# One pool of eight PSUM banks in place of three pairs and a fixed one, in an attention and feed-forward block on eight cores

**Profile.** One profiled execution on the slowest core, in us unless ns is written; L12 is line 12 of the kernel. 1 busy time (PEld: TensorE's weight loads), 2 busy tenths in 40 slices (PEclk: granted clock), 3 DMA queues, 4 the chain that ended last, 5 costly groups with the idle time before them and its releaser, 6 DMA issues.

```text
span 365.2 us, 6063 instructions; the slowest of 8 cores (350.0 to 365.2 us)
## 1 busy us (share of the span) xinstructions
PE 325.8 (89%) x2329; PEld 182.7 (50%) x2329; DVE 244.7 (67%) x305; ACT 172.6 (47%) x199; POOL 114.5 (31%) x186
## 2 busy tenths in 40 slices
...
GB/s 163 329 188 66 184 122 116 138 205 67 2 118 0 4 3 37 206 195 158 64 120 72 77 29 62 52 59 169 161 36 15 4 22 102 0 21 108 28 0 115
DMA packets 19804, 33.02 MB, mean 90 GB/s; under 512 B 3776, under 2 KB 9472, under 8 KB 19776
## 3 DMA queue, kind: packets, MB, share of 16 engines
...
q10 hardware_dynamic: 512, 0.79, 1.3%
...
## 4 chain that ended last, share of the span: by engine, by line
PE 60%; DVE 13%; DMA 10%; ACT 6%; SPq 4%; POOL 3%; issue 3%; ACTq 0%; DVEq 0%
PE pv L705 15%; DVE pmax L926 9%; PE pair L651 9%; PE pair L681 9%; PE pair L555 7%; PE pair L566 5%; ACT pt L807 5%; DMA sc<-rsum_dram 5%; PE pair L594 4%; DMA qs<-mrow 3%; PE pair L658 3%; PE pair L608 2%; PE pair L595 2%; DVE rmax L936 1%; DMA x<-x_in_dram 1%
## 5 line engine op out<-in xcount | busy, mean ns | idle before, releaser
L926 DVE TENSOR_REDUCE pmax<-pair 128x2 f32<-128x1024 f32 (+3 forms) x160 | 172.9, 1114 | 41.2 <-PE pair L658 20.2
L807 ACT ACTIVATE pt<-pair 128x1024 f32<-128x1024 f32 x144 | 143.6, 1030 | 106.7 <-PE pair L681 105.9
L705 PE MATMUL pv<-pt,v_aug 128*17 128x512 f32 (+3 forms) x768 | 86.7, 545 | 0.8 <-ACT pt L807 0.4
L651 PE MATMUL pair<-ks,qs 48*128 48x512 f32 (+3 forms) x384 | 74.9, 417 | 8.2 <-ACT pt L807 3.7
L681 PE MATMUL pair<-qs,ks 50*128 50x512 f32 (+3 forms) x384 | 70.0, 411 | 9.3 <-DMA qs<-mrow 4.1
L1082 POOL TENSOR_SCALAR_AFFINE_SELECT pt<-pt 128x256 f32<-128x256 f32 (+1 forms) x48 | 23.1, 482 | 146.8 <-ACT pt L807 146.5
L681 PEld LDWEIGHTS pair<-qs,ks 50*128 50x128 f32 x384 | 35.2, 198 | 51.9 <-ACT pt L807 17.7
L651 PEld LDWEIGHTS pair<-ks,qs 48*128 48x128 f32 x384 | 36.6, 197 | 44.4 <-ACT pt L807 13.8
L658 PEld LDWEIGHTS pair<-maskr,identr 64*128 64x128 f32 x384 | 36.2, 199 | 2.1
L658 PE MATMUL pair<-maskr,identr 64*128 64x128 f32 (+1 forms) x384 | 37.1, 271 | 0.0
L1077 POOL TENSOR_SCALAR_AFFINE_SELECT pt<-pt 128x256 f32<-128x256 f32 x64 | 24.4, 408 | 22.9 <-ACT pt L807 22.9
...
## 6 DMA issues: line engine op xcount, KB each, us to landing
...
```

The costliest lines, as they stand in the source:

```text
L651: last = nc.tensor.matmul(bank[:, a, n * w:(n + 1) * w], fr(qs[g][rows, p, i * P:(i + 1) * P]), fr(ks[g][rows, p, key0:key0 + w]), start=( ...
L705: last = nc.tensor.matmul(pv[32 * h:32 * h + VC, half, f:HALF], v_aug[b][:, jj, g * QH + h, :], src[:, a, at:at + HALF - f], start=(j == 0 ...
L807: nc.scalar.activation(pt_of(q, r)[:], bank_of("E", q, r)[:], ACT.Exp, scale=SCORE_SCALE).then_inc(signal["act", "E"], 1)
L926: nc.vector.tensor_reduce(pmax[:, :, pairs[0]:pairs[-1] + 1, i, c], src, AX, ALU.max).then_inc(signal["dve", "MAX"], 1)
```

**Old kernel.**

| | before |
|---|---|
| median of three runs (lowest to highest) | 368.74 us (364.74 to 373.87) |
| the profiled execution's own time | 366.89 us |
| span of its slowest core (core 1) | 365.2 us |
| spans of the eight cores | 350.0 to 365.2 us |
| TensorE matmul, busy | 325.8 us (89%) |
| VectorE, busy | 244.7 us (67%) |
| ScalarE, busy | 172.6 us (47%) |
| GpSimd, busy | 114.5 us (31%) |

**Computes.**

```python
def reference(x, w_qkv, b_qkv, w_out, b_out, base_w, base_b, lora_A, lora_B, router_w, router_b):
    xn = layernorm(x)                                    # x: 16 x 1024 x 256, float32
    # attention
    q, k, v = split(xn @ w_qkv.T + b_qkv)                # 16 heads of 16
    q, k = rope(q), rope(k)                              # even and odd columns are rotated as pairs
    scores = q @ k.T / sqrt(16); scores[above the diagonal] = -inf
    attn = (softmax(scores) @ v) @ w_out.T + b_out
    # feed forward
    gating = bfloat16(softmax(xn @ router_w.T + router_b))   # 8 experts
    mid = xn @ lora_A                                        # rank 8
    ffn = xn @ base_w.T + base_b + 2.0 * einsum('bsr,erd,bse->bsd', mid, lora_B, gating)
    return x + attn + ffn
```

**Patch.** The eight PSUM banks become one tensor. A step takes one bank or two, which need not be neighbours: V, MAX, E, SS and the last out chunk take two, every other step one. PV takes one bank at the first step of each half and keeps it until it has been evacuated, so its banks are in the list too. A step waits for all former holders of its banks. The projection QK of 512 rows, formerly one step for even and odd columns together, becomes two; a feed-forward chunk F and an out chunk O cover 256 rows instead of 512, and a store follows each. The step lists of all five engines and the list of banks are new. The 32 warm-up matmuls are spread over all banks and take over the clearing of the PV pair from VectorE. ScalarE's projection and GpSimd's products, which the lists of before do not call, are dropped.

```diff
-NPAIR = 3
+NBANK = 8
 PT_RING = 6
-WARM_UP = 32
...
 ORDER = {
     "pe": steps("""
...
-    PV.4.5 E.4.13 MAX.5.19 O.0.0 MT.0.6 O.0.1 E.4.14 MAX.6.0-1 E.4.15 MAX.6.2 PV.4.6 MAX.6.3 E.4.16 MAX.6.4 PV.4.7 MAX.6.5 E.4.17 MAX.6.6 PV.4.8 E.5.0
...
-    E.7.9-11 PV.7.4 E.7.12-13 PV.7.5 E.7.14 PV.7.6 E.7.15-16 SS.1.0 E.7.17 PV.7.7-9 SV.1.0 SS.1.1 O.1.1 SV.1.1 O.1.0 LP.1.0
...
+    E.4.12 MAX.5.19 O.0.0 O.0.3 MT.0.6 E.4.13 MAX.6.0-1 E.4.14 MAX.6.2 O.0.2 MAX.6.3 E.4.15 MAX.6.4 PV.4.6 E.4.16 MAX.6.5 E.4.17 PV.4.7 MAX.6.6 E.5.0
+    MAX.6.7 O.0.1 E.5.1 MAX.6.8 E.5.2 PV.4.8 E.5.3 MAX.6.9 PV.4.9 E.5.4 MAX.6.10-11 E.5.5 PV.5.0 MAX.6.12 E.5.6 MAX.6.13 PV.5.1 E.5.7 MAX.6.14 PV.5.2
...
+    E.7.11-12 PV.7.5 E.7.13 SS.1.0 E.7.14-15 PV.7.6 E.7.16-17 PV.7.7 SV.1.0 PV.7.8-9 O.1.2 SS.1.1 O.1.0 SV.1.1 O.1.1 LP.1.0
...
-PAIR = (
-    "012012120102100210210120210120101201012012012012012012010210210210210210210212201020120120120121020120120120102012012012"
...
+BANKS = (
+    "012345670452301457623023450167450167234501674230167523450670132456701367450126745013674501267450136745236701452367045672"
...
-FILLS = [s for s in ORDER["pe"] if s[0] in ("T", "QK", "V", "VB", "GT", "F", "MAX", "MT", "E", "O", "SS")]
-assert len(FILLS) == len(PAIR)
-PAIR_OF = {s: int(PAIR[n]) for n, s in enumerate(FILLS)}
-BEFORE = {s: next((t for t in FILLS[:n][::-1] if PAIR_OF[t] == PAIR_OF[s]), None) for n, s in enumerate(FILLS)}
+def banks_needed(kind, b, idx):
+
+    return 2 if kind in ("V", "MAX", "E", "SS") or (kind, b, idx) == ("O", B - 1, 2) else 1
+
+
+FILLS = [s for s in ORDER["pe"] if s[0] in ("T", "QK", "V", "VB", "GT", "F", "MAX", "MT", "E", "O", "SS") or (s[0] == "PV" and s[2] in PV_FIRST)]
+BANKS_OF, BEFORE = {}, {}
+_held, _at = {}, 0
+for _step in FILLS:
+    BANKS_OF[_step] = sorted(int(BANKS[_at + n]) for n in range(banks_needed(*_step)))
+    _at += len(BANKS_OF[_step])
+    BEFORE[_step] = sorted({_held[n] for n in BANKS_OF[_step] if n in _held})
+    _held.update({n: _step for n in BANKS_OF[_step]})
+assert _at == len(BANKS)
...
-        pair = [ctx.enter_context(nc.psum_tensor(f"pair{n}", [P, 2, HALF], f32)) for n in range(NPAIR)]
-        pv = ctx.enter_context(nc.psum_tensor("pv", [P, 2, HALF], f32))
+        psum = ctx.enter_context(nc.psum_tensor("psum", [P, NBANK, HALF], f32))
...
         def bank_of(kind, b, idx):
-            return pair[PAIR_OF[kind, b, idx]]
+            banks = BANKS_OF[kind, b, idx]
+            if len(banks) == 1:
+                return psum[:, banks[0], :]
+            return psum[:, banks[0]:banks[1] + 1:banks[1] - banks[0], :]
+
+        def values_of(q, half):
+            return bank_of("PV", q, PV_FIRST[half])
...
-            def free_pair(*step):
-                before = BEFORE[step]
-                if before is not None:
-
+            def free_banks(*step):
+                for before in BEFORE[step]:
                     if before[0] == "SS":
                         pe.wait_ge(last_scaled, before[2] + 1)
...
+                    elif before[0] == "PV":
+                        pe.wait_ge(*made("EV", before[1], PV_FIRST.index(before[2])))
                     else:
                         pe.wait_ge(*made(*before))
                 return bank_of(*step)
...
-            def project_qk(b, u):
-                bank = free_pair("QK", b, u)
+            def project_qk(b, n):
+                bank = free_banks("QK", b, n)
+                u, eo = divmod(n, 2)
                 g, half = divmod(u, 2)
...
-                for eo in range(2):
-                    for k in range(KD):
-                        last = nc.tensor.matmul(bank[:, eo, :], wqk[:, k, 2 * g + eo, :], xnT[:, k, half * HALF:(half + 1) * HALF], start=(k == 0), stop=(k == KD - 1))
+                for k in range(KD):
+                    last = nc.tensor.matmul(bank, wqk[:, k, 2 * g + eo, :], xnT[:, k, half * HALF:(half + 1) * HALF], start=(k == 0), stop=(k == KD - 1))
                 last.then_inc(signal["pe", "QK"], 1)
...
-                for n in range(HBLK):
-                    i = HBLK * c + n
+                for n in range(2):
+                    i = 2 * c + n
...
-                    if q > 0:
-                        pe.wait_ge(*made("EV", q - 1, half))
-                    else:
-                        pe.wait_ge(cleared, 2)
+                    free_banks("PV", q, u)
+                    if q == 0:
                         pe.wait_ge(v_ones_ready, 1)
...
-                        last = nc.tensor.matmul(pv[32 * h:32 * h + VC, half, f:HALF],
+                        last = nc.tensor.matmul(values_of(q, half)[32 * h:32 * h + VC, f:HALF],
...
-            for _ in range(WARM_UP):
-                nc.tensor.matmul(pair[NPAIR - 1][:, 1, 0:P], warm[:], warm[:], start=True, stop=True)
+            for n in range(NBANK):
+                for c in range(HBLK):
+                    nc.tensor.matmul(psum[:, n, c * P:(c + 1) * P], warm[:], warm[:], start=True, stop=True)
```

More of the change, by code:

```diff
@@ L83 @@
     "pe": steps("""
[L84 to L95, removed]
@@ L100 @@
-    E.5.15 MAX.7.4 PV.5.6 E.5.16 MAX.7.5 E.5.17 PV.5.7 MAX.7.6 E.6.0 MAX.7.7 PV.5.8 E.6.1 MAX.7.8 PV.5.9 MAX.7.9 E.6.2 MAX.7.10 PV.6.0 E.6.3 MAX.7.11
-    E.6.4 MAX.7.12 E.6.5 MAX.7.13 PV.6.1 E.6.6 MAX.7.14 E.6.7 MAX.7.15 E.6.8 MAX.7.16 E.6.9 MAX.7.17 PV.6.2 MAX.7.18 E.6.10 PV.6.3 E.6.11 MAX.7.19
-    E.6.12 PV.6.4 E.6.13 MT.0.8 E.6.14 PV.6.5 E.6.15 PV.6.6 E.6.16-17 PV.6.7 E.7.0-1 PV.6.8-9 E.7.2-4 PV.7.0 E.7.5-6 PV.7.1 E.7.7 PV.7.2 E.7.8 PV.7.3
-    E.7.9-11 PV.7.4 E.7.12-13 PV.7.5 E.7.14 PV.7.6 E.7.15-16 SS.1.0 E.7.17 PV.7.7-9 SV.1.0 SS.1.1 O.1.1 SV.1.1 O.1.0 LP.1.0
+    T.0.1 T.0.0 QK.0.0-1 T.0.3 T.0.2 QK.0.4 QK.0.2-3 V.0.3 V.0.2 V.0.0-1 QK.0.5 QK.0.7 VB.0.0 QK.0.6 GT.0.0 F.0.2-3 MAX.0.0-2 F.0.1 F.0.0 MAX.0.3-5
@@ new lines @@
+    T.1.1 T.1.0 MAX.0.6-7 QK.1.1 MAX.0.8-10 T.1.2 QK.1.0 MT.0.0 V.1.0 T.1.3 MAX.0.11-12 QK.1.2-3 MAX.0.13 E.0.0 MAX.0.14 QK.1.4 E.0.1 MAX.0.15 E.0.2
+    QK.1.5 MAX.0.16 E.0.3 MAX.0.17 QK.1.6 MAX.0.18-19 V.1.2 QK.1.7 MAX.1.0 E.0.4 MAX.1.1 MT.0.1 V.1.1 MAX.1.2-5 V.1.3 MAX.1.6 E.0.5 PV.0.0 E.0.6
+    MAX.1.7 PV.0.1 E.0.7 MAX.1.8 PV.0.2 E.0.8 MAX.1.9 PV.0.3 MAX.1.10 E.0.9 PV.0.4 GT.1.0 MAX.1.11-12 F.1.0 MAX.1.13 E.0.10 MAX.1.14 F.1.1 MAX.1.15
+    E.0.11 MAX.1.16 PV.0.5 E.0.12 MAX.1.17-19 E.0.13 F.1.2 MT.0.2 MAX.2.0 E.0.14 MAX.2.1-3 E.0.15 PV.0.6 MAX.2.4 E.0.16 MAX.2.5 F.1.3 MAX.2.6 E.0.17
@@ new lines @@
+    MAX.2.7 PV.0.7 E.1.0 MAX.2.8 PV.0.8 E.1.1 MAX.2.9 PV.0.9 E.1.2 MAX.2.10 E.1.3 MAX.2.11 E.1.4 MAX.2.12 E.1.5 PV.1.0 MAX.2.13 E.1.6 MAX.2.14 PV.1.1
+    E.1.7 MAX.2.15 E.1.8 PV.1.2 MAX.2.16 E.1.9 PV.1.3 MAX.2.17 E.1.10 MAX.2.18 PV.1.4 MAX.2.19 E.1.11 PV.1.5 E.1.12 MAX.3.0 MT.0.3 E.1.13 MAX.3.1
+    E.1.14 PV.1.6 E.1.15 MAX.3.2-3 E.1.16 MAX.3.4 PV.1.7 MAX.3.5 E.1.17 MAX.3.6 PV.1.8 E.2.0 MAX.3.7 PV.1.9 E.2.1 MAX.3.8 E.2.2 MAX.3.9 E.2.3-4
+    MAX.3.10 PV.2.0 MAX.3.11 E.2.5 MAX.3.12 PV.2.1 E.2.6 MAX.3.13 PV.2.2 E.2.7 MAX.3.14-15 E.2.8 MAX.3.16 PV.2.3 MAX.3.17 E.2.9 PV.2.4 E.2.10
@@ new lines @@
+    MAX.3.18-19 E.2.11 PV.2.5 E.2.12 MAX.4.0 MT.0.4 E.2.13 MAX.4.1 E.2.14 PV.2.6 MAX.4.2 E.2.15 MAX.4.3 E.2.16 MAX.4.4-5 E.2.17 PV.2.7 E.3.0 MAX.4.6
+    E.3.1 PV.2.8 E.3.2 MAX.4.7 PV.2.9 MAX.4.8 E.3.3 MAX.4.9 E.3.4 MAX.4.10-11 E.3.5 PV.3.0 MAX.4.12 E.3.6 PV.3.1 E.3.7 MAX.4.13 PV.3.2 E.3.8
+    MAX.4.14-15 E.3.9 MAX.4.16 PV.3.3 E.3.10 MAX.4.17 PV.3.4 E.3.11 MAX.4.18 E.3.12 PV.3.5 E.3.13 MAX.4.19 E.3.14 PV.3.6 MAX.5.0 E.3.15 MT.0.5 MAX.5.1
+    E.3.16 MAX.5.2 PV.3.7 MAX.5.3 E.3.17 MAX.5.4 PV.3.8 E.4.0 MAX.5.5 PV.3.9 E.4.1 MAX.5.6 E.4.2 MAX.5.7 E.4.3 MAX.5.8 E.4.4 MAX.5.9 PV.4.0 E.4.5
@@ new lines @@
+    MAX.5.10 E.4.6 PV.4.1 MAX.5.11 E.4.7 MAX.5.12 PV.4.2 E.4.8 MAX.5.13-14 E.4.9 PV.4.3 MAX.5.15 E.4.10 MAX.5.16 PV.4.4 E.4.11 MAX.5.17 PV.4.5 MAX.5.18
+    E.4.12 MAX.5.19 O.0.0 O.0.3 MT.0.6 E.4.13 MAX.6.0-1 E.4.14 MAX.6.2 O.0.2 MAX.6.3 E.4.15 MAX.6.4 PV.4.6 E.4.16 MAX.6.5 E.4.17 PV.4.7 MAX.6.6 E.5.0
+    MAX.6.7 O.0.1 E.5.1 MAX.6.8 E.5.2 PV.4.8 E.5.3 MAX.6.9 PV.4.9 E.5.4 MAX.6.10-11 E.5.5 PV.5.0 MAX.6.12 E.5.6 MAX.6.13 PV.5.1 E.5.7 MAX.6.14 PV.5.2
+    MAX.6.15 E.5.8 MAX.6.16-17 E.5.9 PV.5.3 E.5.10 MAX.6.18-19 E.5.11 PV.5.4 E.5.12 MAX.7.0 MT.0.7 E.5.13 MAX.7.1 E.5.14 PV.5.5 MAX.7.2 E.5.15
@@ new lines @@
+    MAX.7.3-4 E.5.16 MAX.7.5 PV.5.6 MAX.7.6 E.5.17 PV.5.7 E.6.0 MAX.7.7 E.6.1 PV.5.8 MAX.7.8 E.6.2 MAX.7.9 PV.5.9 E.6.3 MAX.7.10 E.6.4 MAX.7.11 PV.6.0
+    E.6.5 MAX.7.12 PV.6.1 MAX.7.13 E.6.6 PV.6.2 MAX.7.14 E.6.7 MAX.7.15 E.6.8 MAX.7.16 E.6.9 MAX.7.17 PV.6.3 E.6.10 MAX.7.18-19 E.6.11 PV.6.4 E.6.12-13
+    MT.0.8 E.6.14 PV.6.5 E.6.15 PV.6.6 E.6.16-17 PV.6.7 E.7.0-1 PV.6.8-9 E.7.2-5 PV.7.0 E.7.6 PV.7.1 E.7.7 PV.7.2 E.7.8 PV.7.3 E.7.9-10 PV.7.4
+    E.7.11-12 PV.7.5 E.7.13 SS.1.0 E.7.14-15 PV.7.6 E.7.16-17 PV.7.7 SV.1.0 PV.7.8-9 O.1.2 SS.1.1 O.1.0 SV.1.1 O.1.1 LP.1.0
@@ L113 @@
[L113 to L116, removed]
+    S.0.1 S.0.0 N.0.1 N.0.0 S.0.3 S.0.2 N.0.3 N.0.2 QK.0.0-1 sum.0.0 QK.0.2-3 lo.0.0 sum.0.1 QK.0.4 lo.0.1 GL.0.0 GA.0.0 VB.0.0 QK.0.6 S.1.3 QK.0.7
@@ new lines @@
```

(97 more changed lines are left out.)

93 lines of the change are left out of this document (34 added, 59 removed).

**Effect.** The edit saved 4.6% of the run time.

The kernel takes 349.62 us (median of four runs, 349.00 to 351.48) against 366.86 us (364.74 to 373.87) before, now with a fourth run. The ratio is 0.954 (95% interval 0.944 to 0.964), 17 us less. The forecast was 360 us with 350 to 368.

A forecast was written before the change was run, and what follows sets the result against it. The prediction took TensorE to bound the kernel, its matmuls busy for 325.8 of 365.2 us, leaving only idle time and the clock to win. Terms 7 + 3 + 2 - 3 = 9 us gave 360 us, 350 to 368 in 8 cases of 10.

The forecast's parts named there:

- a few places of the lists: Out product's wait behind the last PV of quad 3, about 3 us saved; out product's end, 2 us saved.
- The waits for a bank: TensorE's 32 short waits for ScalarE's exponentials and VectorE's maxima to read a pair: two thirds of 11.2 us saved, 7 us.
- half a step more is free at all times: The PV pair was mostly half empty, so the pool gives room for about half a step more ahead of the readers.
- The long wait of the out product: First out product waits 6.5 us for scaled heads; three more MAX steps before it hide about 3 us.
- The closing chain: At the end, half of the first chunk's out-product matmuls move before the last factors: 2 us saved.
- These three terms: Savings forecast in bank waits, 7 us, the out product's long wait, 3 us, and the closing chain, 2 us.
- 3 us for more waits and more steps: Cost of more semaphore waits, more and shorter steps, and an exponential or maximum reading two banks apart: 3 us.
- may give something more or take it back: TensorE's granted clock, 0.91 in the stretch with the long wait and 0.96 in the next; no size given.

**Why the prediction named the right side and missed the size.**

**Main cause, shown.** The gain comes from the new step lists and the bank pool together; neither gained alone in the kernels tried. With the step lists of before, the pool in the steady part left the mean core span at 357.4 us, where it had been. With the new lists but PV's two banks taken out of the pool again in the steady part, the kernel took 366.6 and 371.1 us in two executions, 17 to 21 us more than the 349.6 us of the change, and the score matmuls waited 20.7 us for banks instead of 2.3 us. With the new lists and both bank lists made by one and the same rule the answer is the same: six shared banks and two for PV gave 376.9 us, all eight shared 358.3 us. The prediction priced the pool and a few places of the lists as separate terms that add up. That is the step that failed at the root. Not tried was a list with the feed-forward steps spread out under the old three pairs, or a new order made for them.

**Why the lists need the banks, only argued.** The new lists leave seven, seven, seven and eight score steps between the last PV of quads 0 to 3 and the first of the next, where before's leave eight, three, four and three. Once PV's results are read out, all eight banks serve the scores in such a gap. But behind quads 4 to 6 it is four each, against ten, three and three, so in sum the gaps grew little (41 steps against 34). How much of the gain hangs on them was not isolated.

**The waits for a bank: nearly the right size, for a reason that fails.** The forecast took 7 of 11.2 us as saved; on the slowest cores it was 11.2 - 2.3 = 8.9 us, and 8.9 us on the mean of the cores (11.1 to 2.3). The reason given for it, that half a step more is free at all times, isn't borne out: the same banks under the old lists left 11.4 us of these waits. The Trainium skill, page "Perfetto Trace Analysis", section "Matmul Optimizations", says to make sure that all 8 PSUM banks are used. These runs agree for the new lists (358.3 us with all eight banks shared, 376.9 us with six), and show for the old ones that it isn't enough: the mean span stayed at 357.4 us.

**The long wait of the out product: right way, sized on one core.** 3 us were forecast from a wait of 6.5 us. On the slowest cores it fell to 1.9 us, but on the mean of the cores only from 4.05 to 2.24 us, 1.8 us.

**The closing chain: right in itself, not in the end.** 2 us were forecast; from the last factors to the end it is 2.3 us shorter (9.9 to 7.6 us). But the whole tail, from the last combined row maxima to the end, takes 46.5 us instead of 45.6 on the mean of the cores. One wait there grew: a PV step waits for a mask, 3.8 us instead of 2.1 on core 5, 3.0 instead of 1.9 on the mean.

**Idle time as a whole: smaller than forecast.** These three terms made 12 us gross. Per core, idle time fell by 7.3 us, because other waits grew, in means of the cores: 3.0 us of a projection for a bank, and 5.7 instead of 3.3 us for the rows of the maxima, beside the mask.

**The missing term: TensorE's busy time.** The forecast subtracted 3 us for more waits and more steps and left the clock without a number, as something that "may give something more or take it back". With the same 2,329 matmuls, busy time fell by 8.4 us per core, from 318.1 to 309.7. The clock deficit explains at most 5.1 us of that; the other 3.3 us are left open, and with PV's banks taken out of the pool again busy time rose by 6.6 us while the clock deficit rose only by 3.3. Nothing of the 3 us of cost can be seen: more and shorter steps under the old lists left TensorE's busy time at 318.4 us, and no step reads two banks apart, since every pair in the new list is of neighbours (a whole exponential took 1,032 ns before and 1,031 ns after on core 5). Between the 9 us of the forecast and the 15.7 us that the mean span fell (17 us of device time), this mis-sized term is more than the whole difference: +3 became -8.4. Nor had the forecast a term for spreading the feed-forward steps, which is the largest single part found.

**What moved the clock.** One part of the lists was isolated: the feed-forward steps of the second sequence, about 13 us of matmuls, stand one by one among the maxima of quads 1 and 2. Put back into one block, with everything else as after, the kernel took 356.7 us, 7 us more, and 8.8 us of clock deficit per core came back, more than the 5.1 us that the whole change had gained. The 7 us are two fifths of the gain in device time; by the mean span it is 10.0 of 15.7 us. Where VectorE's maxima set the pace, TensorE of core 5 was busy for 4.38 of 6 us without these steps and for 6.00 of 6 us with them, and without them its clock then stood at 0.50 for some 24 us. The Trainium skill, page "TensorE: Matmul & The Clock Gate", section "A second HAM failure mode: psum-queue depth-cycling", describes a kernel whose matmul groups cycle through PSUM banks with frequent small idle pieces and whose clock moves between the two levels for it. The trace agrees as far as the order of events goes: waits of 0.86 and 0.64 us between 102 and 108 us, then 0.50. But short waits alone don't rank the kernels: with the new lists and PV's banks taken out of the pool the score steps waited 20.5 us per core at a clock deficit of 21.0 us, with the feed-forward block 4.3 us at 26.5 us.

**What it was not.** Single-bank projections, feed-forward and out chunks with before's lists and pairs gave 363.7 us, 0.8% less. Later transposes of the row maxima, by five score steps in four quads, cost about 3 us, which is hardly clear of the noise; they lengthened the waits for the rows by only 0.9 us per core, so little slack was taken away and what slack is worth stays open. With the feed-forward block put back the mean span was still 5.7 us below before's; this rest of the gain was not split further.
